# A four-layer graph kernel on 4096 nodes: queries of the first attention layer projected from ranked rows, energy and the Newton step taken off VectorE, and six mask tiles lent to that layer's ring

## The chip, the core and the metric

The kernel runs on one core of a Trainium2 chip, as one program. The metric is the device time in microseconds of one execution, beside which the span of the profiled execution is given (first to last instruction).

## What is computed

The reference chains four graph layers over x (4096 x 256, fp32) and one symmetric adjacency matrix with about five neighbours a node, each with a residual and a layer norm:

```python
x = _layernorm(x + L0(x))   # relu([x W_self + b, (mask @ x / deg) W_nb + b] W_comb + b)
x = _layernorm(x + L1(x))   # 8 heads: att = (Q K^T) * s + (Q we + be), masked; hard = (att == max) / 8; hard @ V
x = _layernorm(x + L2(x))   # softmax(Q K^T / 16, masked) @ V @ Wo + bo
x = _layernorm(x + L3(x))   # relu(x w_self^T + (adj @ x[:, 0]) * sum(w_neigh))
```

## The kernel before

A tile is 128 nodes (`P`); there are `T` = 32 of them. The order on each engine is written out by hand; engines wait for each other by semaphores, and each engine works its list in order.

**Setup and aggregation (`a_gpsimd`, `a_sync`, `a_tensor`, `a_scalar`, `a_vector`).** GpSimd loads the 32 adjacency tiles as int32 and lets the DMA cast them to fp8 (`s_adj`). TensorE makes one pass per tile, `a` = 0 to 31: 32 matmuls of 128x512 (L476). Between them, at fixed places `c` in the pass, it puts other work: `pack` (L399, 32 matmuls of nine columns that turn a mask tile into words), `turn` and `project` of tile a-2 (L430; L441 and L443: K, then Q and V, of the normed row x1), and `own` (L422). There is a pack per pass and two in passes 6, 12, 18 and 24, since `packs_of(a)` has to be through by pass 26. VectorE's round is `post(a-1)` (L691 to L714: residual, moments, and a Newton step that refines ScalarE's square root L515), `energy(a-2)` (L721: K scaled plus the energy weights), and `lists` of each packed tile (L628 to L682: the up to 16 neighbours of each node). A pack needs the words of the one before taken over by `lists` (L651). After the last list come `classes` and `ranks`, which sort the nodes by degree; `turn` of tile `LISTED` = 26 waits for them. Rows x1|Q and K|V of each node are stored to `rows1`.

**Handover.** GpSimd writes the ranked table (`make_table`, L292) and reads it back, `clear` sets half of the region to zero (L301), and it waits until all rows are stored.

**First attention layer (`first_layer`).** Over ranked tiles with `CAPS[t]` neighbours each (15 falling to 1), GpSimd gathers one row pair of the node itself and `CAPS[t]` rows K|V (L1098) into a ring of 27 slots, whose places `placed` sets ahead; a tile may be gathered once TensorE has summed the last tile that lay there (`summed`). ScalarE copies the gathered query to PSUM (L1210), VectorE forms products, maxima and picks (L1260, L1303, L1322), and TensorE sums them (L1175, L1177), turns and projects for the next layer (L1185, L1191).

**Second attention layer (`second_layer`).** The same with a ring of 40 smaller slots: gathers (L1098), then a scatter of the tile five back (L1381), all on GpSimd's queue. **Last layer**: TensorE multiplies all mask tiles once more (L1655), and rows go out.

## Time and profile before

| | us |
|---|---|
| runs | 1098.71, 1102.24, 1102.58 (median 1102.24) |
| profiled execution | 1102.47, its span 1100.7 |
| aggregation, passes 3 to 26 | 83.3 to 390 |
| ranks to first gather | 410 to 474.7 |
| first attention layer | 474.7 to 748.5 |
| second attention layer | 748.5 to 997 |
| last layer | 997 to 1100.7 |

The two layers in the middle are cut where GpSimd issues the first gather of each. A stage is worth what its last wait is worth, so the stages are read one by one.

### The profile page before, as it was taken

How to read it: one execution, taken by the hardware profiler on the slowest of the kernel's cores; microseconds unless marked ns; L12 is line 12 of the kernel's file. 1: busy time of each engine (PE TensorE's matmuls, PEld its weight loads, DVE VectorE, ACT ScalarE, POOL GpSimd, SP SyncE). 2: the span in 40 equal slices, each digit the busy share in tenths (PEclk: the TensorE clock that was granted, in tenths of full speed). 3: DMA queues.
4: the chain of work that ended last, by engine and by line, in shares of the span. 5: the costliest groups of instructions: out<-in, count | busy, mean ns of one | idle time of the engine just before them, and what ended most of it. 6: DMA issues, size and time to landing. Idle time of an engine off the chain costs nothing. (4 is left out here: it accounts for less than half of the span.)

```text
span 1100.7 us, 14568 instructions
## 1 busy us (share of the span) xinstructions
PE 809.8 (74%) x4320; PEld 522.6 (47%) x4320; DVE 724.4 (66%) x2386; ACT 287.8 (26%) x744; POOL 423.5 (38%) x429
## 2 busy tenths in 40 slices
PE   6989899899899969724346777773576667761974
PEld 5745455455455435413235555552464445540653
DVE  4688887887888882308468888980555656661375
ACT  0511111121111112100002222231454344431275
POOL 0400000000000007553577777726777777750000
PEclk9999999999999999956678898996788888895987
DMA  9676776766775113343678898964444444425012
GB/s 273 64 93 119 113 108 115 103 111 119 110 108 99 50 60 92 90 151 97 175 214 254 258 286 281 312 202 131 121 131 126 126 140 135 151 80 173 1 57 95
DMA packets 77084, 151.97 MB, mean 138 GB/s; under 512 B 12945, under 2 KB 41619, under 8 KB 77008
## 3 DMA queue, kind: packets, MB, share of 16 engines
q0 software_dynamic: 30336, 92.21, 39.2%
q1 hardware_dynamic: 46672, 58.87, 15.8%
q8 instruction: 34, 0.56, 0.2%
q14 instruction: 42, 0.34, 0.1%
HBM read 171.69 MB, written 34.77 MB: 188 GB/s over the span
## 5 line engine op out<-in xcount | busy, mean ns | idle before, releaser
L476 PE MATMUL ps<-s_region,s_adj 128*128 128x512 f16 x1024 | 250.0, 389 | 0.0
L1098 POOL DMA_INDIRECT s_region<-rows,s_region x175 | 175.3, 1002 | 85.1 <-issue 60.8
L1098 POOL DMA_INDIRECT s_region<-x,s_region x143 | 147.7, 1033 | 65.8 <-issue 42.1
L476 PEld LDWEIGHTS ps<-s_region,s_adj 128*128 128x128 fp8e4 x1024 | 99.9, 100 | 119.4 <-issue 28.1
L1411 PE MATMUL ps<-s_region,s_cf 128*128 128x256 f32 x350 | 105.6, 463 | 57.0 <-ACT s_region L1443 56.9
L1469 DVE CUSTOM_DVE_ANT_0 ps<-s_region 128x256 f32<-128x256 f32 x175 | 69.1, 458 | 93.9 <-DMA s_region<-x,s_region 93.5
L271 POOL DMA_DIRECT2D s_adj<-in_adj_tiles x32 | 17.3, 540 | 291.0 <-PE ps L399 260.2
L1411 PEld LDWEIGHTS ps<-s_region,s_cf 128*128 128x128 f32 x350 | 77.6, 232 | 83.0 <-ACT s_region L1443 53.8
L1177 PE MATMUL ps<-s_region,s_cf 128*128 128x256 f32 x350 | 96.5, 433 | 0.0
L1260 DVE TENSOR_TENSOR s_region<-s_region,ps 128x1024 f32<-128x1024 f32 (+8 forms) x32 | 51.5, 1611 | 61.6 <-DMA s_region<-rows,s_region 61.6
L1175 PE MATMUL ps<-s_region,s_cf 128*128 128x256 f32 x64 | 25.4, 483 | 89.7 <-DVE s_region L1322 89.7
L1177 PEld LDWEIGHTS ps<-s_region,s_cf 128*128 128x128 f32 x350 | 78.7, 225 | 14.6
L1443 ACT ACTIVATE s_region<-s_region 128x256 f32<-128x256 f32 x175 | 73.3, 496 | 1.0
L443 PE MATMUL ps<-s_weights,s_region 128*128 128x512 f32 x128 | 62.9, 615 | 0.0
L1175 PEld LDWEIGHTS ps<-s_region,s_cf 128*128 128x128 f32 x64 | 11.0, 210 | 101.1 <-DVE s_region L1322 71.1
L515 ACT ACTIVATE s_stat<-s_stat 128x1 f32<-128x1 f32 x32 | 6.5, 203 | 191.1 <-DVE s_stat L706 191.1
L1322 DVE TENSOR_TENSOR s_region<-s_region,ps 128x1024 f32<-128x1024 f32 (+8 forms) x32 | 51.6, 1612 | 1.1
L1303 DVE TENSOR_REDUCE s_region<-s_region 128x32 f32<-128x1024 f32 (+8 forms) x32 | 51.0, 1594 | 0.1
L1191 PE MATMUL ps<-s_weights,s_comb 128*128 128x256 f32 x128 | 38.1, 422 | 15.1 <-ACT s_comb L1228 15.1
L1423 PE MATMUL ps<-s_weights,s_region 128*128 128x256 f32 x128 | 37.4, 416 | 15.2 <-ACT s_region L1447 15.2
L1678 PE MATMUL ps<-s_weights,s_region 128*128 128x256 f32 x128 | 39.0, 431 | 11.2 <-ACT s_region L1725 10.8
L399 PE MATMUL ps<-s_packb,s_adj 128*128 128x9 bf16 x1024 | 30.3, 167 | 20.6 <-DVEq L651 20.4
(216 smaller groups left out, 1355.3 us busy)
## 6 DMA issues: line engine op xcount, KB each, us to landing
s_adj<-in_adj_tiles POOLq DMA_DIRECT2D x32, 512.0 KB, 8.1
rows<-s_region SPq DMA_DIRECT2D x32, 264.0 KB, 2.1
s_region<-in_xx SPq DMA_DIRECT2D x32, 256.0 KB, 3.0
rows<-s_region SPq DMA_DIRECT2D x32, 256.0 KB, 2.4
s_region<-yst SPq DMA_DIRECT2D x4, 1032.0 KB, 9.0
s_adj<-in_xT SPq DMA_DIRECT2D x4, 1024.0 KB, 9.4
x<-s_comb SPq DMA_DIRECT2D x32, 128.0 KB, 4.1
q<-s_weights SPq DMA_DIRECT2D x32, 128.0 KB, 4.2
```

The source lines that it names most:

```text
L443: mm = pe.matmul(BANK_QV, x1T[:, k * P:(k + 1) * P], wqkv[:, k, D:3 * D], start=(k == 0), stop=(k == KD - 1))
L476: mm = pe.matmul(BANK_A[a % 2], adj8[:, a, c, :], xp[:, c, :], start=(c == 0), stop=(c == T - 1))
L1098: pool.indirect_dma_start(out=out_ap, out_offset=None, in_=src, in_offset=bass.IndirectOffsetOnAxis(ap=idx, axis=0), bounds_check=last, oo ...
L1177: mm = pe.matmul(bank, ident, block[:, 1 + k, D:2 * D], start=False, stop=(k == CAPS[t]))
L1191: mm = pe.matmul(ps[:, 0, D:2 * D], turnt[:, k * P:(k + 1) * P], w_both[:, k, :], start=(k == 0), stop=(k == KD - 1))
L1260: dve.tensor_tensor(keys, keys, q, ALU.mult).then_inc(S["multiplied"], 1)
L1303: front(dve.tensor_reduce(lg3, block[:, 1:, 0:D].rearrange("p s (h n) -> p s h n", n=HD), AX.X, ALU.add))
L1322: dve.tensor_tensor(values, values, pk3.rearrange("p s (h o) -> p s h o", o=1).to_broadcast([P, n, H, HD]), ALU.mult).then_inc(S["picked"], 1)
L1411: mm = pe.matmul(bank, ident, block[:, k, :], start=(k == 0), stop=(k == CAPS[t]))
L1443: act.activation(block[:, k, :], block[:, k, :], ACT.Copy, scale=p[:, k:k + 1]).then_inc(S["weighed"], 1)
L1469: ins = dve.tensor_tensor_reduce(spare, block[:, k, :], qb[t % LANES], 1.0, 0.0, ALU.mult, ALU.add, lg[t % 2][:, k:k + 1])
L1678: mm = pe.matmul(bank, x3T[v][:, k * P:(k + 1) * P], w3s[:, k, :], start=(k == 0), stop=(k == KD - 1))
```

## The change

It does four things. (1) In the aggregation Q is no longer projected: one 512-wide product gives K|V, and a bf16 matmul with the energy weights in three parts (`we3`, made once at setup) adds the energy to K, in place of `energy` on VectorE. (2) The Newton step goes to ScalarE as six small rows after its square root; in `lists` two copies are left out. The ranks' counts get a bank of their own, so `turn` no longer waits for them, and `pack` moves from place 0 to 4 and `project` from 5 to 6. (3) In the first layer TensorE turns the gathered x of each tile (`turn_own`) and projects the query (`ask`); ScalarE copies the turned x in between. (4) The last six mask tiles, free after the aggregation, are cleared by a second memset on GpSimd and lent to the first layer's ring, which is then 27 slots plus a part of 11.6; `placed2` chooses between the two. GpSimd loads these mask tiles again in the second layer, at tiles 6 to 11, and the last layer waits for them.

```diff
-RING1 = 27
+WHOLE = 2 * ROW
+RING1 = 27 * ROW
...
+def placed2(sizes, ring, spare):
+
+    owner, at, out = [None] * (ring + spare), [0, ring], []
+    ends = [ring, ring + spare]
+    for t, n in enumerate(sizes):
+        best = None
+        for k in range(2):
+            a = at[k] if at[k] + n <= ends[k] else (0, ring)[k]
+            if a + n > ends[k]:
+                continue
+            taken = max([-1] + [o for o in owner[a:a + n] if o is not None])
+            if best is None or taken < best[0]:
+                best = (taken, a, k)
+        taken, a, k = best
+        out.append((a, taken if taken >= 0 else None))
+        owner[a:a + n] = [t] * n
+        at[k] = a + n
+    return out
 
 
...
+SPARED = 6
+SPARE1 = SPARED * N // 4
+PLACE1 = placed2([(c + 2) * ROW for c in CAPS], RING1, SPARE1)
...
-        r1, kv1 = own1[:, 0:ROW], own1[:, ROW:2 * ROW]
+        kv1, r1 = own1[:, 0:ROW], own1[:, ROW:2 * ROW]
...
+            pool.memset(adj8[:, T - SPARED:T, :, :].rearrange("p t c i -> p (t c i)").bitcast(F32), 0.0)
             pool.memset(carve(CLEAR, CLEAR), 0.0).then_inc(s["cleared"], 1)
...
-                sp.wait_ge(s["qv_ready"], t + 1)
                 sp.wait_ge(s["x1_ready"], t + 1)
-                sp.dma_start(rows(r1, t), row1[t % 2]).then_inc(st_out[t % 2], 16)
-                sp.wait_ge(s["k_ready"], t + 1)
-                sp.dma_start(rows(kv1, t)[:, 0:2 * D], kvr1[t % 2]).then_inc(st_out[t % 2], 16)
+                sp.wait_ge(s["kv_ready"], t + 1)
+                sp.dma_start(rows(r1, t), row1[t % 2][:, 0:ROW]).then_inc(st_out[t % 2], 16)
+                sp.dma_start(rows(kv1, t)[:, 0:2 * D], row1[t % 2][:, D:3 * D]).then_inc(st_out[t % 2], 16)
 
...
-                if t == LISTED:
-                    pe.wait_ge(s["ranked"], 2)
...
-                    pe.wait_ge(s["k_ready"], t)
-                    pe.wait_ge(s["qv_ready"], t)
-                for k in range(KD):
-                    pe.matmul(BANK_K[:, 0:D], x1T[:, k * P:(k + 1) * P], wqkv[:, k, 0:D], start=(k == 0), stop=(k == KD - 1))
-                for k in range(KD):
-                    mm = pe.matmul(BANK_QV, x1T[:, k * P:(k + 1) * P], wqkv[:, k, D:3 * D], start=(k == 0), stop=(k == KD - 1))
-                mm.then_inc(s["qkv_done"], 1)
+                    pe.wait_ge(s["kv_ready"], t)
+                else:
+                    pe.wait_ge(s["setup"], 5)
+                pe.matmul(BANK_KV, x1T[:, 0:P], wkv[:, 0, :], start=True, stop=False)
+                pe.matmul(BANK_KV[:, 0:D], onesb, we3, start=False, stop=False)
+                pe.matmul(BANK_KV, x1T[:, P:2 * P], wkv[:, 1, :], start=False, stop=True).then_inc(s["kv_done"], 1)
 
...
-                pe.wait_ge(s["x1T_ready"], LISTED)
-                pe.matmul(BANK_X, upperb, cls, start=True, stop=True)
+                pe.matmul(BANK_R, upperb, cls, start=True, stop=True)
...
-                    if c == 0 and packs and a:
+                    if c == 4 and packs and a:
...
-                    if a >= 2 and c == 5:
+                    if a >= 2 and c == 6:
...
-                act.wait_ge(s["moments"], 2 * t + 1)
-                act.activation(RSTD[u], RSTD[u], ACT.Sqrt).then_inc(s["rstd_ready"], 1)
-                act.wait_ge(s["moments"], 2 * t + 2)
+                r, w, tmp, nm = RSTD[u], NEWT[u], TMP[u], NMEAN[u]
+                act.wait_ge(s["moments"], t + 1)
+                st(act.activation(r, r, ACT.Sqrt))
+                st.wait()
+                st(act.activation(tmp, r, ACT.Copy, scale=r))
+                st.wait()
+                st(act.activation(tmp, tmp, ACT.Copy, scale=w))
+                st.wait()
+                st(act.activation(tmp, tmp, ACT.Copy, bias=1.5, scale=-0.5))
+                st.wait()
+                st(act.activation(r, r, ACT.Copy, scale=tmp))
+                st.wait()
+                st(act.activation(nm, MV[u][:, 0:1], ACT.Copy, scale=r))
+                st.wait()
+                st(act.activation(nm, nm, ACT.Copy, scale=-1.0))
+                st.wait()
                 if t >= 2:
                     act.wait_ge(st_out[u], 32 * (t // 2))
-                act.activation(row1[u][:, 0:D], yb[u], ACT.Identity, bias=NEWT[u], scale=RSTD[u]).then_inc(s["x1_ready"], 1)
...
-                act.wait_ge(s["qkv_done"], t + 1)
-                act.activation(row1[u][:, D:2 * D], BANK_QV[:, 0:D], ACT.Copy)
-                act.activation(kvr1[u][:, D:2 * D], BANK_QV[:, D:2 * D], ACT.Copy, scale=1.0 / H).then_inc(s["qv_ready"], 1)
+                act.wait_ge(s["kv_done"], t + 1)
+                act.activation(row1[u][:, D:2 * D], BANK_KV[:, 0:D], ACT.Copy, scale=SCALE1)
+                act.activation(row1[u][:, 2 * D:3 * D], BANK_KV[:, D:2 * D], ACT.Copy, scale=1.0 / H).then_inc(s["kv_ready"], 1)
...
-                st(dve.tensor_copy(kgrpf, kgrp))
-                st.wait()
-                st(dve.tensor_tensor(node, kgrpf.rearrange("p (s o) -> p s o", o=1).to_broadcast([P, SLOTS, WORD]),
+                st.wait()
+                st(dve.tensor_tensor(node, kgrp.rearrange("p (s o) -> p s o", o=1).to_broadcast([P, SLOTS, WORD]),
                                      cf[:, C_BIT:C_BIT + WORD].rearrange("p (o b) -> p o b", o=1).to_broadcast([P, SLOTS, WORD]), ALU.add))
                 st.wait()
                 st(dve.scalar_tensor_tensor(out=key[1], in0=key[0].bitcast(I32), scalar=0.0, in1=key[1],
                                             op0=ALU.is_gt, op1=ALU.mult))
                 st.wait()
-                top16(n16, key[1], key[0])
-                st(dve.tensor_copy(listf[:, t, :], n16))
...
-                dve.wait_ge(s["rstd_ready"], t + 1)
-                st(dve.tensor_scalar(w, w, r, r, ALU.mult, ALU.mult))
-                st.wait()
-                st(dve.tensor_scalar(w, w, -0.5, 1.5, ALU.mult, ALU.add))
-                st.wait()
-                st(dve.tensor_tensor(r, r, w, ALU.mult))
-                st.wait()
-                dve.scalar_tensor_tensor(out=w, in0=MV[:, 0:1], scalar=-1.0, in1=r, op0=ALU.mult, op1=ALU.mult).then_inc(s["moments"], 1)
-
-            def energy(t):
-                u = t % 2
-                dve.wait_ge(s["qkv_done"], t + 1)
-                if t >= 2:
-                    dve.wait_ge(st_out[u], 32 * (t // 2))
-                dve.scalar_tensor_tensor(out=kvr1[u][:, 0:D], in0=BANK_K[:, 0:D], scalar=SCALE1, in1=web[:, :],
-                                         op0=ALU.mult, op1=ALU.add).then_inc(s["k_ready"], 1)
 
...
+            st(dve.tensor_scalar(full, web[:, :], float(HD) ** 0.5, None, ALU.mult))
+            st.wait()
+            in_rows(we3)
+            st.wait()
+            dve.sem_inc(s["setup"], 1)
...
-                if a >= 2:
-                    energy(a - 2)
...
-                at, n = PLACE1[t][0], CAPS[t] + 2
-                return ring1[:, at:at + n, :]
+                at, n = PLACE1[t][0], (CAPS[t] + 1) * ROW
+                return ring_at(at + n, D), ring_at(at, n).rearrange("p (s n) -> p s n", n=ROW)
+
+            spared = adj8[:, T - SPARED:T, :, :].rearrange("p t c i -> p (t c i)").bitcast(F32)
+
+            def ring_at(at, n):
+
+                return carve(at, n) if at < RING1 else spared[:, at - RING1:at - RING1 + n]
 
...
+                    gather(pool, ring_at(at + CAPS[t] * ROW, WHOLE), own1, tabw[:, t, 2 * SLOTS:2 * SLOTS + 1], N - 1, lane(S, "own_in", t), False)
                     for k in range(CAPS[t]):
-                        gather(pool, block[:, 2 + k, :], rows1, tabw[:, t, k:k + 1], 2 * N - 1, lane(S, "kv_in", t), True)
+                        gather(pool, block[:, k, :], rows1, tabw[:, t, k:k + 1], 2 * N - 1, lane(S, "kv_in", t), True)
...
+                def turn_own(t):
+                    pe.wait_ge(lane(S, "own_in", t), 16 * (t // LANES) + 16)
+                    for k in range(KD):
+                        mm = pe.transpose(ps[:, 1, k * P:(k + 1) * P], block_of(t)[0][:, k * P:(k + 1) * P], ident)
+                    mm.then_inc(S["own_turned"], 1)
+
+                def ask(t):
+                    pe.wait_ge(S["ownT_ready"], t + 1)
+                    for k in range(KD):
+                        mm = pe.matmul(asked(t), ownT[:, k * P:(k + 1) * P], wq1[:, k, :], start=(k == 0), stop=(k == KD - 1))
+                    mm.then_inc(S["queried"], 1)
+
+                turn_own(0)
+                ask(0)
                 for t in range(T + 4):
+                    if t + 1 < T:
+                        assert PLACE1[t + 1][1] is None or PLACE1[t + 1][1] < t
+                        turn_own(t + 1)
                     if t >= 4:
                         project(t - 4)
+                    if t + 1 < T:
+                        ask(t + 1)
                     if t < T:
                         total(t)
                     if 3 <= t < T + 3:
                         turn(t - 3)
 
...
-                def query(t):
-
-                    act.wait_ge(lane(S, "own_in", t), 16 * (t // LANES) + 16)
-                    if t >= 2:
-                        act.wait_ge(S["multiplied"], t - 1)
-                    act.activation(ps[:, 4 + t % 2, 0:D], block_of(t)[:, 0, D:2 * D], ACT.Copy).then_inc(S["queried"], 1)
+                def own_turned(t):
+
+                    act.wait_ge(S["own_turned"], t + 1)
+                    if t:
+                        act.wait_ge(S["queried"], t)
+                    act.activation(ownT, ps[:, 1, 0:D], ACT.Copy).then_inc(S["ownT_ready"], 1)
...
+                    if 6 <= t < 6 + SPARED:
+                        load_mask(pool, T - SPARED + t - 6)
...
+                pe.wait_ge(u3["mask_in"], 16 * SPARED)
...
```

TensorE in the aggregation, a pass with one pack at place 0, before (`s_packb` is the pack, `s_weights` K and then Q|V):

```order
L399 MATMUL ps<-s_packb,s_adj 128x9 x32
L476 MATMUL ps<-s_region,s_adj 128x512 x2
L430 MATMUL ps<-s_cf,s_region 128x128 x2
L476 MATMUL ps<-s_region,s_adj 128x512 x3
L441 MATMUL ps<-s_weights,s_region 128x256 x2
L443 MATMUL ps<-s_weights,s_region 128x512 x2
L476 MATMUL ps<-s_region,s_adj 128x512 x7
```

The same pass now:

```order
L451 MATMUL ps<-s_cf,s_region 128x128 x2
L495 MATMUL ps<-s_region,s_adj 128x512 x2
L422 MATMUL ps<-s_packb,s_adj 128x9 x32
L495 MATMUL ps<-s_region,s_adj 128x512 x2
L462 MATMUL ps<-s_weights,s_region 128x512
L463 MATMUL ps<-s_region 128x256
L464 MATMUL ps<-s_weights,s_region 128x512
```

The two 256-wide fp32 matmuls have gone, one of bf16 has come, and the pack stands behind `turn`.

TensorE in the first layer, one tile with five slots, before (sum of the tile, turn, projection for the next layer):

```order
L1175 MATMUL ps<-s_region,s_cf 128x256
L1177 MATMUL ps<-s_region,s_cf 128x256 x5
L1185 MATMUL ps<-s_cf,s_comb 128x128 x2
L1191 MATMUL ps<-s_weights,s_comb 128x256 x2
```

And now, where L1246 is `turn_own` and L1252 is `ask`:

```order
L1226 MATMUL ps<-s_region,s_cf 128x256 x5
L1234 MATMUL ps<-s_cf,s_comb 128x128 x2
L1246 MATMUL ps<-s_cf,s_adj 128x128 x2
L1240 MATMUL ps<-s_biasb,s_comb 128x256
L1240 MATMUL ps<-s_web,s_comb 128x256
L1252 MATMUL ps<-s_weights 128x256 x2
L1224 MATMUL ps<-s_region,s_cf 128x256
```

Two transposes and two 256-wide fp32 matmuls are added per tile, and stand ahead of the sum of the tile.

GpSimd's queue in the handover and in the second layer, now (L1136 are gathers, L1455 scatters, L1459 mask tiles):

```order
L318 DMA s_region<-table 128x32x40
L323 MEMSET s_adj 128x6144
L324 MEMSET s_region 128x4096
L1136 DMA s_region<-rows,s_region 128x1056
```

and at two tiles of the second layer:

```order
L1136 DMA s_region<-x,s_region 128x256 x6
L1455 DMA yst<-s_region 4096x258
L1459 DMA s_adj<-in_adj_tiles 128x4096
L1136 DMA s_region<-x,s_region 128x256 x6
L1455 DMA yst<-s_region 4096x258
L1459 DMA s_adj<-in_adj_tiles 128x4096
```

Before, neither the row of L323 nor those of L1459 were there.

## Rows read from the trace of the kernel before

**Rows 1.** Busy time by stage: start:end, length, engines, TensorE clock, DMA share, GB/s

```profile
83.30:390.00 306.70, 289.33 (x2021) 159.04 (x2018) 247.59 (x904) 52.90 (x144) 12.68 (x24) 0.98 0.63 104
...
474.70:534.00 59.30, 17.31 (x62) 13.88 (x62) 22.72 (x14) 1.65 (x4) 35.04 (x35) 0.62 0.51 147
...
621.00:737.50 116.50, 88.73 (x350) 65.47 (x351) 106.60 (x263) 33.18 (x95) 80.23 (x81) 0.94 0.86 275
...
817.50:868.00 50.50, 35.38 (x126) 26.02 (x124) 27.73 (x132) 20.99 (x58) 38.92 (x39) 0.86 0.43 129
```

**Rows 2.** Waits in 83.3 to 390: who for whom, sum, times, longest

```profile
PE ps L399 <- DVEq L651: 17.2, 9, 3.1
```

**Rows 3.** Timeline of VectorE, one round: start, length, row

```profile
188.12 0.48 DVE L691 SCALAR_TENSOR_TENSOR s_region<-ps,s_rdlow,s_region 128x256 f32<-128x256 f32 x1
...
190.72 0.16 DVE L706 RECIPROCAL s_stat<-s_stat 128x1 f32<-128x1 f32 x1
...
192.27 0.18 DVE L640 TENSOR_REDUCE s_stat<-ps 128x1 f32<-128x32 f32 x1
...
196.86 0.18 DVE L673 CAST s_region<-s_region 128x16 f32<-128x16 int32 x1
...
199.80 0.17 DVE L682 COPY s_listf<-s_stat 128x16 f32<-128x16 f32 x1
199.90 0.48 DVE L691 SCALAR_TENSOR_TENSOR s_region<-ps,s_rdlow,s_region 128x256 f32<-128x256 f32 x1
```

**Rows 4.** Timeline of TensorE in three passes

```profile
172.88 1.12 PE L441 MATMUL ps<-s_weights,s_region 128*128 128x256 f32 x4
173.84 1.88 PE L443 MATMUL ps<-s_weights,s_region 128*128 128x512 f32 x4
175.55 1.67 PE L476 MATMUL ps<-s_region,s_adj 128*128 128x512 f16 x7
...
182.53 0.94 PE L399 MATMUL ps<-s_packb,s_adj 128*128 128x9 bf16 x32
...
194.10 0.94 PE L399 MATMUL ps<-s_packb,s_adj 128*128 128x9 bf16 x32
...
423.43 0.38 PE L430 MATMUL ps<-s_cf,s_region 128*128 128x128 f32 x2
```

**Rows 5.** Timeline of ScalarE, the square root of one tile

```profile
202.69 0.20 ACT L515 ACTIVATE s_stat<-s_stat 128x1 f32<-128x1 f32 x1 [6.55 <-DVE s_stat L706]
```

**Rows 6.** Timeline of VectorE, first and last of the nine rows for `bias3`

```profile
18.24 0.42 DVE L574 TENSOR_TENSOR s_region<-ps,s_biasb 128x256 f32<-128x256 f32 x1 [1.46 <-PE ps L370]
...
21.20 0.48 DVE L588 SCALAR_TENSOR_TENSOR s_region<-s_region,s_cf 128x256 bf16<-128x256 bf16 x1
```

**Rows 7.** Timeline of GpSimd, handover and first wait for the ring

```profile
410.18 1.72 POOL L288 DMA_DIRECT2D rows<-s_listf  x1 [71.72 <-DVEq L764]
...
462.02 3.51 POOL L301 MEMSET s_region<- 128x4096 f32 x1 [5.19 <-DMA s_region<-table]
474.71 1.10 POOL L1098 DMA_INDIRECT s_region<-rows,s_region  x1 [9.18 <-issue]
...
521.30 1.01 POOL L1098 DMA_INDIRECT s_region<-rows,s_region  x1 [14.19 <-PE ps L1177]
```

**Rows 8.** Timeline of TensorE, the turn that waits for the ranks

```profile
410.03 0.66 PE L430 MATMUL ps<-s_cf,s_region 128*128 128x128 f32 x2 [6.42 <-DVEq L764]
```

**Rows 9.** Groups by line, GpSimd, 474 to 1000: busy, mean ns, idle before

```profile
L1098 POOL DMA_INDIRECT s_region<-rows,s_region x175 | 175.3, 1002 | 85.1 <-issue 60.8 <-PE ps L1177 24.0 <-DVE s_region L1260 0.3
L1098 POOL DMA_INDIRECT s_region<-x,s_region x143 | 147.7, 1033 | 65.8 <-issue 42.1 <-DMA x<-s_comb 22.5 <-DVE s_region L1493 0.9
```

**Rows 10.** DMA queues, 100 to 300: packets, MB, share of 16 engines

```profile
q0 software_dynamic: 2682, 9.74, 53.1%
```

**Rows 11.** The mask loads' line: length in ns, and time to landing

```profile
L271 POOL DMA_DIRECT2D s_adj<-in_adj_tiles x32: 528/528/770, 18.3 to 337.9; - x32
...
DMA to landing us min/median/max: 7.7/8.1/23.8
```

More of the change, by code:

```diff
@@ L159, in build_program @@
         a0 += 1024
-        row1 = [carve(a0 + ROW * u, ROW) for u in range(2)]
-        a0 += 2 * ROW
-        kvr1 = [carve(a0 + 2 * D * u, 2 * D) for u in range(2)]
-        a0 += 4 * D
+        row1 = [carve(a0 + 3 * D * u, 3 * D) for u in range(2)]
+        a0 += 6 * D
         key = [carve(a0 + 256 * k, 256) for k in range(2)]
@@ L548, in a_vector @@
             st(dve.tensor_copy(gword, cf[:, C_GROUP:C_GROUP + WORDS]))
-            for u in range(2):
-                st(dve.memset(row1[u][:, 2 * D:ROW], 0.0))
             st(dve.tensor_scalar(absent[:, :], diag[:, :], 0.0, -98.0, ALU.is_equal, ALU.mult))
@@ L770, in a_vector @@
                 st(dve.tensor_copy(web[:, h * HD:(h + 1) * HD], web[:, 0:HD]))
+            st.wait()
+            st(dve.tensor_scalar(full, web[:, :], float(HD) ** 0.5, None, ALU.mult))
+            st.wait()
+            in_rows(we3)
+            st.wait()
+            dve.sem_inc(s["setup"], 1)
             lists(0)
@@ L855, in tensor @@
                     for k in range(KD):
-                        mm = pe.transpose(ps[:, 0, k * P:(k + 1) * P], d_own[:, D + k * P:D + (k + 1) * P], ident)
+                        at = own_width - D + k * P
+                        mm = pe.transpose(ps[:, 0, k * P:(k + 1) * P], d_own[:, at:at + P], ident)
                     mm.then_inc(L["turned_q"], 1)
-                    pe.wait_ge(L["qT"], t + 1)
+                    if hardmax:
+                        pe.wait_ge(L["qT"], t * 2 + 1)
+                        pe.sem_inc(paced, 1)
+                        for j in range(KD):
+                            for k in range(KD):
+                                mm = pe.matmul(ps[:, 0, j * P:(j + 1) * P], d_wq[:, k, j * P:(j + 1) * P], d_xT[:, k * P:(k + 1) * P],
+                                               start=(k == 0), stop=(k == KD - 1))
+                        mm.then_inc(L["turned_q"], 1)
+                    pe.wait_ge(L["qT"], t * (2 if hardmax else 1) + (2 if hardmax else 1))
                     pe.sem_inc(paced, 1)
@@ L1076, in build_program @@
         w_right = weights[:, KD * D:2 * KD * D].rearrange("p (k n) -> p k n", k=KD)
-        w_both = weights[:, 2 * KD * D:3 * KD * D].rearrange("p (k n) -> p k n", k=KD)
+        both1 = [biasb[:, :], web[:, :]]
+        both2 = [weights[:, (2 * KD + k) * D:(2 * KD + k + 1) * D] for k in range(KD)]
         tabf = tabw[:, 0:T, :].bitcast(F32)
@@ L1125, in first_layer, with asked, pick_of @@
             bn1 = [stat2[:, 0:6], stat2[:, 40:46]]
-            pick = ps[:, 1, 0:SLOTS * H]
+            ownT = weights[:, 3 * D:4 * D]
+            def asked(t):
+                return ps[:, 4 + t % 2, 0:D]
+            def pick_of(t):
+                return ps[:, 4 + t % 2, D:D + SLOTS * H]
             Y_BANKS = (2, 3, 6, 7)
@@ L1169, in total @@
                 def total(t):
-                    block, bank = block_of(t), sums_of(t)
+                    (x, block), bank = block_of(t), sums_of(t)
                     pe.wait_ge(S["picked"], t + 1)
@@ L1251, in vector @@
                 dve.wait_ge(s["tab_in"], 32)
-                front(dve.tensor_scalar(negb, tabf[:, :, SLOTS:2 * SLOTS], beb[:, 0:1], None, ALU.add))
+                front(dve.tensor_scalar(negb[:, :, 0:SLOTS - 1], tabf[:, :, SLOTS + 1:2 * SLOTS], beb[:, 0:1], None, ALU.add))
+                front.wait()
+                for c in sorted(set(CAPS)):
+                    t0, g = CAPS.index(c), CAPS.count(c)
+                    front(dve.tensor_scalar(negb[:, t0:t0 + g, c:c + 1], absent[:, t0:t0 + g].rearrange("p (t o) -> p t o", o=1), 0.0, beb[:, 0:1],
+                                            ALU.mult, ALU.add))
+                front.wait()
                 def product(t):
                     n = CAPS[t] + 1
-                    keys = block_of(t)[:, 1:, 0:D]
-                    q = ps[:, 4 + t % 2, 0:D].rearrange("p (o n) -> p o n", o=1).to_broadcast([P, n, D])
+                    keys = block_of(t)[1][:, :, 0:D]
+                    q = asked(t).rearrange("p (o n) -> p o n", o=1).to_broadcast([P, n, D])
                     dve.wait_ge(lane(S, "kv_in", t), landed(t, lambda v: CAPS[v]))
@@ L1574, in _ @@
                 a_sync(sp)
-                either(sp, 0, s["k_ready"], T)
+                either(sp, 0, s["kv_ready"], T)
             @block.tensor
@@ L1579, in _ @@
                 a_tensor(pe)
-                either(pe, 1, s["qkv_done"], T)
+                either(pe, 1, s["kv_done"], T)
             @block.scalar
@@ L1584, in _ @@
                 a_scalar(act)
-                either(act, 2, s["qv_ready"], T)
+                either(act, 2, s["kv_ready"], T)
             @block.vector
```

121 lines of the change are left out of this document (67 added, 54 removed).

## The prediction, made before the change was run

> **What bounds the kernel now.** I read the stages first [rows 1]. In the aggregation stage (83.3 to 390 us) TensorE is busy 289 of 307 us and VectorE 248, so either could set the pace. The timeline of VectorE decides it [rows 3]: `post` starts at 188.12, the lists of the next tile at 192.27, and the next `post` at 199.90, with no row between that waits for longer than a semaphore. Its round is 11.78 us here, and it is in step with TensorE, whose packs start 11.57 us apart (182.53 and 194.10, [rows 4]). The waits show who is late: nine packs of TensorE waited 17.2 us in sum for VectorE to free the bank of words, 3.1 us at worst [rows 2]. So the stage has two engines within 2% of each other, and VectorE is the later.
>
> From the ranks on, GpSimd is the chain. It starts on the table at 410.18, has it back at 462.02, clears half of the region, and waits 9.18 us for the last rows to be stored before the first gather at 474.71 [rows 7]. In the first attention layer its 175 gathers take 1.00 us each and 0.30 between them; 24.0 us more are waits for TensorE's sum of an older tile, that is for room in the ring [rows 9]. VectorE, busy 23 of 59 us at the layer's start and 107 of 116 at its end [rows 1], is slower than the gathers only on the small tiles. In the second layer the 143 gathers stand 1.3 us apart again [rows 9], so what is put on that queue is paid.
>
> **The change, term by term.**
>
> *Aggregation, VectorE.* From the end of the reciprocal (190.72 + 0.16) to the first row of the lists (192.27) are 1.39 us: the wait for ScalarE's root, four small rows and `energy`. All leave VectorE; about 0.07 of gap stays, so a `post` is 1.32 us shorter [rows 3]. In `lists` one cast goes (0.18 and its gap, 0.2) and the last copy (199.80 to 199.90, 0.1): 0.3 us. Between the first list and the ranks lie 27 posts and 32 lists: 27 x 1.32 + 32 x 0.3 = 45.2 us. Against it stands the new setup ahead of the first list, nine rows like the nine that made `bias3` (18.24 to 21.20 + 0.48, 3.44 us [rows 6]), 3.5 us on the path. Net -41.7.
>
> *Aggregation, TensorE.* The K product and the QV product take 172.88 to 175.55, 2.67 us, of which QV 1.71 [rows 4]. Now one 512-wide pair (1.71) and one bf16 row of 256 columns, for which I take 0.2. That saves 0.75 per pass, so a pass with one pack needs 11.57 - 0.75 = 10.8 and one with two about 0.9 more (a pack is 0.94, [rows 4]). The 24 passes from 83.3 to 390 then need 20 x 10.8 + 4 x 11.7 = 263 us on TensorE; on VectorE 306.7 - 24 x 1.32 - 28 x 0.3 = 266.6. VectorE still decides, by 4 us, and the 41.7 stand.
>
> *ScalarE's chain.* A root is 0.20 us [rows 5]. Six more of its size with a dependence between them are no row of this trace: not under 0.20 each, and I take 0.24, the step of VectorE's small rows. x1 then comes 7 x 0.24 = 1.7 us after the reciprocal, where it came after 1.2. Behind it on ScalarE waits `projections`, and TensorE's `turn` needs x1. `turn` stands a full pass later, about 5 us after x1 is there, so this costs nothing in steady passes; if VectorE lags by a full double pass it is up to 0.5 us in each of four, inside the range.
>
> *Handover.* From 410.18 to the first gather were 64.5 us [rows 7]. TensorE's path in it loses the 6.42 us wait for the ranks [rows 8], 0.75 in each of four passes, and at least 0.75 at the end: 54.4 are left. GpSimd's own path was 51.84 to the first memset and 3.51 in it; the new memset of 6144 columns is 3.51 x 6144 / 4096 = 5.3, and 0.4 to the first gather: 61.1. GpSimd's is the longer now, so the handover shrinks by 3.4 only, and the memset of the lent tiles is paid in full.
>
> *First layer, ring.* Placed by `placed2`, tile 2 lies in the lent tiles and waits for nobody, tile 3 waits for tile 0, tile 4 and 5 for tile 1, and later ones for tiles four back or more. Tile 3 is asked for after 16 + 9 + 9 gathers of 1.305, at +44.4 us; tile 0 was summed just before 521.30, at +46.6 [rows 7]. One wait of 2.2 us is left of 24.0, of which five ordinary gaps of 0.3 come back: -20.3. Against it, TensorE gets two transposes (0.38, [rows 4]) and two 256-wide fp32 matmuls (0.96, the K product) per tile. In the last stretch, 621 to 737.5 with 19 tiles, it is busy 88.7 us [rows 1]; 19 x 1.34 = 25.5 more make 114, over VectorE's 106.6. Where tiles have three or four slots TensorE's chain becomes the longer one by some tenths per tile. I take +2 (0 to +8). Net -18.3.
>
> *Second layer, mask tiles.* Six reloads stand between the gathers. A reload's row is 0.53 us [rows 11] and its gap 0.3: 6 x 0.83 = +5.0. In the stretch 817.5 to 868, which holds them, VectorE is busy 27.7 of 50.5 us [rows 1], so nothing hides it. DMA: a mask tile is 0.524 MB; 9.74 MB took 53.1% of 200 us, 5.7 us of all engines per tile [rows 10]. Six are 34 us beside 0.43 x 50.5 = 22 us [rows 1], 56 in 55.5: just full, and GpSimd looks at results only four tiles later.
> By the Trainium skill (DMA: Bandwidth & Descriptors, SWDGE vs HWDGE vs iDMA) GpSimd has a single queue whose rings are drained in order, so a gather issued behind a mask tile waits for it. Row 11 agrees as far as it goes: with four mask tiles in flight one landed after 23.8 us where 8.1 is the median. By the rule the layer would be DMA-bound there; that is the second case below.
>
> *Sum.* -41.7 - 3.4 - 18.3 + 5.0 = -58.4, on the profiled execution's 1102.47 us, which is within 0.03% of the median, 1102.24. Forecast 1044 us.
>
> **Rivals.**
> 1. *All terms as above*, 0.58: 1044, own range 1036 to 1052.
> 2. *The reloads clog GpSimd's queue.* For it: [rows 10, 11], the stretch is full. Against: it holds for six tiles, VectorE idles 45% there and can catch up. If each tile's gathers come later by 2 to 3 us more and this is handed on: +12 to +18, 1056 to 1062. 0.15.
> 3. *The ring's gain doesn't arrive*, since TensorE or the DMA queues (share 0.86 in the last stretch [rows 1]) take the place of the ring: -18.3 becomes about -5, 1057. 0.11.
> 4. *VectorE and TensorE don't overlap so well* in the aggregation, both being within 2%; a stall of 0.4 us per pass, ten in all: 1054. 0.09 (this overlaps the own range of 1).
> 5. *Slower.* Each reload holds what stands behind it as long as the worst landing, 23.8 us, in place of 5.7. Without the second layer the gain is 63.4 us; at 10.6 us per reload it is used up. At 23.8 the kernel takes 1102.5 - 63.4 + 6 x 23.8 = 1182. Against: in the aggregation they landed in 8.1 us beside other traffic. 0.02.
> 6. *It does less than it says*: the ring has its room, but ScalarE's chain holds `turn` in every pass. It would need 1.1 us per small row to lengthen the pass at all (5 us of slack and 0.75 us won by TensorE, over 7 rows is 0.8), against 0.20 [rows 5]. Then the aggregation keeps its old pace: 1102.5 - 16.7 = 1086. 0.03.
> The rest, 0.02, is for less than 1034.
>
> **How the numbers follow.** From the cases: low 1033 (reloads at half price, memset partly hidden, five us of luck in the layers), high 1061, which leaves out the upper end of case 2 and cases 5 and 6. A difference of 0.5% (5.5 us) is about what these measurements tell from none. Only case 5 is slower, and hardly any falls within 0.5%: 0.95 faster, 0.02 same, 0.03 slower.
>
> **What would show it.** After the change: packs of single passes 10.8 us apart or a little more, and 24 passes in about 267; the table started near 368; two memsets of 5.3 and 3.5 us ending just before the first gather, near 430; one wait of about 2 us for the ring and no other; the second layer's first gather some 255 us after the first layer's; six direct DMAs of 0.5 us in the second layer, and this 5 us longer. Wrong if the packs still wait for VectorE by microseconds, if rows of ScalarE's chain take 0.4 us and more, if products in the first layer wait for TensorE, or if gathers land later than 5 us behind the reloads.

## The result: 1045 us, 5.1% less than before

| | us |
|---|---|
| changed, 4 runs | 1042.33 to 1049.03, median 1045.37 |
| before, beside them | 1098.71 to 1102.58, median 1102.01 |
| ratio | 0.9487, 95% interval 0.9465 to 0.9509 |
| profiled execution of the changed kernel | 1049.03, its span 1047.2 |

Later, on another chip, the changed kernel gave 1045.03 (six runs), ratio 0.9477 (0.9453 to 0.9501). The profiled execution is the slowest of the four. By stage, from the two profiles (cut at the start of the third pass's ScalarE row, the start of the table, the first gather of each layer, and the last scatter):

| stage | before | after | difference | predicted |
|---|---|---|---|---|
| start, to pass 3 | 83.3 | 89.3 | +6.0 | +3.5 |
| pass 3 to the table | 326.9 | 280.3 | -46.5 | -45.2 |
| table to first gather | 64.5 | 61.9 | -2.6 | -3.4 |
| first attention layer | 273.7 | 257.1 | -16.7 | -18.3 |
| second, to the last scatter | 239.8 | 244.9 | +5.1 | +5.0 |

The rest, from the start of the last scatter to the end of the span, took 112.5 before and 113.8 after, where the prediction had no difference. In all profiles it lay between 110.6 and 112.9 where GpSimd loads no mask tiles between the second layer's gathers, and between 112.2 and 114.5 where it does. 0.8 us of that is the way from the last scatter to VectorE's next memset (9.2 us without such loads, 10.05 with six); the rest of it stays open.

**The aggregation.** Its middle passes, as in [rows 1]:

```profile
89.00:353.00 264.00, 261.83 (x1955) 142.59 (x1954) 210.65 (x723) 89.92 (x289) 12.74 (x24) 1.00 0.71 119
```

24 passes take 264 us where they took 307. VectorE at the seam of two rounds (compare [rows 3]):

```profile
100.56 0.48 DVE L724 SCALAR_TENSOR_TENSOR s_region<-ps,s_rdlow,s_region 128x256 f32<-128x256 f32 x1 [1.36 <-ACT s_region L526]
...
103.16 0.16 DVE L739 RECIPROCAL s_stat<-s_stat 128x1 f32<-128x1 f32 x1
103.24 0.17 DVE L675 TENSOR_REDUCE s_stat<-ps 128x1 f32<-128x32 f32 x1
...
111.29 0.48 DVE L724 SCALAR_TENSOR_TENSOR s_region<-ps,s_rdlow,s_region 128x256 f32<-128x256 f32 x1 [0.70 <-ACT s_region L526]
```

The lists now begin 0.08 us after the start of the reciprocal, where it was 1.55 us: a post is 1.47 us shorter. The round is 10.73 us, of which 0.70 is a wait for the pass: 10.03 of work. TensorE in the same pass, against [rows 4]:

```profile
100.81 0.95 PE L422 MATMUL ps<-s_packb,s_adj 128*128 128x9 bf16 x32
...
102.05 1.02 PE L462 MATMUL ps<-s_weights,s_region 128*128 128x512 f32 x2
102.91 0.27 PE L463 MATMUL ps<-s_region 128*128 128x256 bf16 x1
103.01 1.02 PE L464 MATMUL ps<-s_weights,s_region 128*128 128x512 f32 x2
103.88 1.46 PE L495 MATMUL ps<-s_region,s_adj 128*128 128x512 f16 x6
...
111.54 0.92 PE L422 MATMUL ps<-s_packb,s_adj 128*128 128x9 bf16 x31
```

Packs are 10.73 apart; the projection takes 102.05 to 103.88, 1.83, where K, Q and V took 2.67. In three single passes up to 122 us VectorE waits like this (1.36, 0.70 and 1.37 us). The first pass with two packs puts it behind, and from there to 353 us it waits for no other engine, in single passes either. TensorE has no wait for the words any more, but its `turn` waits for x1 behind each pass with two packs (89 to 353 us: sum, times, longest):

```profile
PE ps L451 <- ACT s_region L552: 2.2, 4, 1.1
```

ScalarE's chain, of which [rows 5] had one row:

```profile
103.35 0.20 ACT L536 ACTIVATE s_stat<-s_stat 128x1 f32<-128x1 f32 x1 [2.39 <-DVE s_stat L739]
103.59 0.29 ACT L538 ACTIVATE s_stat<-s_stat 128x1 f32<-128x1 f32 x1
...
105.37 0.60 ACT L552 ACTIVATE s_region<-s_region,s_stat 128x256 f32<-128x256 f32 x1
```

Seven rows in 2.02 us, 0.29 each; in this pass `turn` comes at 110.89, long after.

**Handover, GpSimd**, against [rows 7]:

```profile
369.60 1.72 POOL L310 DMA_DIRECT2D rows<-s_listf  x1 [58.12 <-DVEq L781]
...
421.54 5.22 POOL L323 MEMSET s_adj<- 128x6144 f32 x1 [5.25 <-DMA s_region<-table]
426.70 3.77 POOL L324 MEMSET s_region<- 128x4096 f32 x1
431.49 1.10 POOL L1136 DMA_INDIRECT s_region<-rows,s_region  x1 [1.02 <-issue]
```

The 9.18 us before the first gather are 1.02 now, and the memset of the lent tiles stands in full.

**The layers.** Groups of GpSimd from 431 to 935, as [rows 9]:

```profile
L1136 POOL DMA_INDIRECT s_region<-x,s_region x143 | 150.2, 1050 | 69.4 <-issue 42.4 <-DMA x<-s_comb 26.2 <-DVE s_region L1572 0.9
L1136 POOL DMA_INDIRECT s_region<-rows,s_region x133 | 133.6, 1004 | 43.4 <-issue 40.3 <-PE ps L1226 2.5 <-PE ps L1252 0.3
```

One wait for the ring, 2.5 us, in place of 24.0. (42 more gathers of the first layer go to the lent tiles and make a group of their own; none waits for a sum.) In the second layer the gathers wait for nothing new. At the end of the first one, VectorE's products of the last tiles:

```profile
665.37 0.95 DVE L1334 TENSOR_TENSOR s_adj<-s_adj,ps 128x768 f32<-128x768 f32 x1 [0.68 <-PE ps L1252]
...
670.00 0.69 DVE L1334 TENSOR_TENSOR s_region<-s_region,ps 128x512 f32<-128x512 f32 x1
...
674.54 0.69 DVE L1334 TENSOR_TENSOR s_region<-s_region,ps 128x512 f32<-128x512 f32 x1 [1.51 <-PE ps L1252]
```

The first and the last of them wait for `ask`. The last product comes 13.1 us after the last gather (661.40); before it was 9.45 (725.00 to 734.45).

### The profile page after: what moved, and what is told of

The parts are those of the page before. It is cut to its first block and busy times, and to the rows that moved or that the text cites. A ratio compares the mean times of both kernels' runs of the same rounds, so it can differ in the third digit from the quotient of the medians.

```text
span 1047.2 us, 14762 instructions
## 1 busy us (share of the span) xinstructions
PE 801.8 (77%) x4416; PEld 530.0 (51%) x4416; DVE 692.3 (66%) x2178; ACT 338.7 (32%) x938; POOL 435.6 (42%) x436
## 3 DMA queue, kind: packets, MB, share of 16 engines
HBM read 184.28 MB, written 34.77 MB: 209 GB/s over the span
## 5 line engine op out<-in xcount | busy, mean ns | idle before, releaser
L495 PE MATMUL ps<-s_region,s_adj 128*128 128x512 f16 x1024 | 244.2, 382 | 0.0
L1136 POOL DMA_INDIRECT s_region<-x,s_region x143 | 150.2, 1050 | 69.4 <-issue 42.4
L1490 PE MATMUL ps<-s_region,s_cf 128*128 128x256 f32 x350 | 104.0, 457 | 63.5 <-ACT s_region L1522 63.5
L1136 POOL DMA_INDIRECT s_region<-rows,s_region x133 | 133.6, 1004 | 43.4 <-issue 40.3
L1490 PEld LDWEIGHTS ps<-s_region,s_cf 128*128 128x128 f32 x350 | 75.9, 228 | 90.3 <-ACT s_region L1522 62.7
L1226 PE MATMUL ps<-s_region,s_cf 128*128 128x256 f32 x266 | 68.6, 412 | 0.0
L1334 DVE TENSOR_TENSOR s_region<-s_region,ps 128x1280 f32<-128x1280 f32 (+8 forms) x24 | 39.1, 1631 | 39.0 <-DMA s_region<-rows,s_region 36.8
L1226 PEld LDWEIGHTS ps<-s_region,s_cf 128*128 128x128 f32 x266 | 55.9, 210 | 9.3
L1759 PE MATMUL ps<-s_weights,s_region 128*128 128x256 f32 x128 | 40.7, 447 | 11.2 <-ACT s_region L1806 10.6
L1136 POOL DMA_INDIRECT s_adj<-rows,s_region x42 | 42.2, 1004 | 12.8 <-issue 12.5
L526 ACT ACTIVATE s_region<-ps,s_rdeg 128x256 f32<-128x256 f32 x32 | 15.2, 474 | 76.8 <-issue 62.5
L1396 DVE TENSOR_TENSOR s_region<-s_region,ps 128x1280 f32<-128x1280 f32 (+8 forms) x24 | 39.2, 1632 | 0.8
L1455 POOL DMA_INDIRECT yst<-s_region x32 | 32.9, 1028 | 15.8 <-issue 7.9
L1377 DVE TENSOR_REDUCE s_region<-s_region 128x40 f32<-128x1280 f32 (+8 forms) x24 | 38.7, 1614 | 0.1
L1296 ACT ACTIVATE s_comb<-ps 128x256 f32<-128x256 f32 x32 | 12.3, 384 | 78.6 <-PE ps L1234 74.2
L1224 PE MATMUL ps<-s_region,s_cf 128*128 128x256 f32 x48 | 17.1, 439 | 26.8 <-DVE s_region L1396 26.7
## 6 DMA issues: line engine op xcount, KB each, us to landing
rows<-s_region SPq DMA_DIRECT2D x32, 264.0 KB, 2.5
```

Source lines behind the costliest of these rows:

```text
L495: mm = pe.matmul(BANK_A[a % 2], adj8[:, a, c, :], xp[:, c, :], start=(c == 0), stop=(c == T - 1))
L1136: pool.indirect_dma_start(out=out_ap, out_offset=None, in_=src, in_offset=bass.IndirectOffsetOnAxis(ap=idx, axis=0), bounds_check=last, oo ...
L1226: mm = pe.matmul(bank, ident, block[:, k, D:2 * D], start=False, stop=(k == CAPS[t]))
L1334: dve.tensor_tensor(keys, keys, q, ALU.mult).then_inc(S["multiplied"], 1)
L1377: front(dve.tensor_reduce(lg3, block[:, :, 0:D].rearrange("p s (h n) -> p s h n", n=HD), AX.X, ALU.add))
L1396: dve.tensor_tensor(values, values, pk3.rearrange("p s (h o) -> p s h o", o=1).to_broadcast([P, n, H, HD]), ALU.mult).then_inc(S["picked"], 1)
```

## The experiments

Stages are cut as in the table; "start" is the time to pass 3.

**1. Newton step back on VectorE.**

```diff
-                st(act.activation(tmp, r, ACT.Copy, scale=r))
...
+                dve.wait_ge(s["rstd_ready"], t + 1)
+                st(dve.tensor_scalar(w, w, r, r, ALU.mult, ALU.mult))
...
```

> The changed kernel with the Newton step back on VectorE (four small rows and the wait for the root, 1.0 us per post), all else as changed. Theory A (VectorE still paces the aggregation, as the prediction had it): 27 x 1.0 = +27 us, the 24 middle passes at 263.7 + 24 = 288, kernel about 1072. Theory B (TensorE paces it now, busy 261.8 of 264 us, with VectorE 0.5 us a pass behind): single passes 10.73 become 11.2, +0.5 each, the double ones +1.0, the middle passes about 278, kernel about 1061. Theory C (TensorE paces with more than 1 us to spare): no change, 1045.

1072.67 us, ratio 0.9744 (0.9711 to 0.9777). Pass 3 to the table: 309.8 against 280.3, +29.5, or 1.13 for each of the 26 posts there. The handover and the layers moved by about 1 us at most; the start was 84.1 and not 89.3, within its run-to-run spread (experiment 6). TensorE waits for the words again, 12.9 us in four waits between 100 and 340:

```profile
PE ps L422 <- DVEq L674: 12.9, 4, 4.6
```

Theory A. A microsecond of VectorE is still paid in full; the busy 261.8 of 264 of TensorE had suggested otherwise.

**2. Energy matmul left out** (L463; the energy is missing from the first layer's scores).

```diff
-                pe.matmul(BANK_KV[:, 0:D], onesb, we3, start=False, stop=False)
```

> The changed kernel without the bf16 matmul that adds the energy to K (the energy is left out of the first layer's scores). Theory A (TensorE paces the aggregation now): each of some 24 passes is shorter by the 0.21 us that this row takes, about 5 us in all, single passes 10.5. Theory B (VectorE paces it): the passes keep 10.7 us.

```profile
107.50 1.02 PE L462 MATMUL ps<-s_weights,s_region 128*128 128x512 f32 x2
108.35 1.02 PE L463 MATMUL ps<-s_weights,s_region 128*128 128x512 f32 x2
109.21 1.46 PE L494 MATMUL ps<-s_region,s_adj 128*128 128x512 f16 x6
```

The projection takes 1.71 instead of 1.83, a single pass 10.62 instead of 10.73, so the row is worth 0.11, not 0.21. And yet pass 3 to the table is 280.12 against 280.34 (1043.44 us, one run): what TensorE gains in single passes it loses behind those with two packs, where its waits for x1 grow from 2.2 to 3.5 us and two packs wait for the words, 0.7 us. Neither theory in its plain form: the engines are level, with VectorE the one that sets the mean.

**3. Ring of 27 slots alone**, with no second memset and no reloads.

```diff
-PLACE1 = placed2([(c + 2) * ROW for c in CAPS], RING1, SPARE1)
+PLACE1 = placed([(c + 2) * ROW for c in CAPS], RING1)
```

> The changed kernel with the ring of 27 slots alone: no lent mask tiles, no second memset, no reloads, everything else as changed. Theory A (terms add up): first attention layer back to about 277 us from first gather to first gather (257.1 + 20.3), handover 61.9 - 5.2 = 56.7, or 55 if TensorE's path of 54.4 is already the longer, second layer back to 239.8; in sum +20.3 - 5.2 - 5.1 = +10 us, about 1055.5. Theory B (the ring gives less than its waits, because TensorE's extra rows take their place): first layer only about +5 to +10, so the kernel is 0 to 5 us faster than the changed one without the lent tiles.

1057.21 us, ratio 0.9593 (0.9564 to 0.9622): Theory A. First layer 279.1, handover 56.2, second layer 241.5. The lent tiles give 22.0 us there and cost 5.7 and 3.3. GpSimd waits for sums nine times:

```profile
POOL s_region L1135 <- PE ps L1225: 27.6, 9, 15.3
```

Against the kernel before (273.7, same ring) the layer is 5.3 longer: that is the price of projecting the query in it, where the prediction had 2. 2.1 of it lies between the first and the last gather, with the waits for sums at 27.6 us where they were 24.0, and 3.3 behind the last gather.

**4. No `turn_own` and no `ask` from the 14th tile on** (those tiles score with an older query).

```diff
...
+                    if t >= 13:
+                        pe.sem_inc(S["queried"], 1)
+                        return
```

> The changed kernel in which TensorE leaves out, from the 14th tile of the first layer on, the two transposes of the gathered x and the two matmuls of its query (the scores of those tiles use an older query); ScalarE's copies and all waits stay. Theory A (the tail is longer because TensorE's chain is the longer one there): the lag from the last gather to the last product, 12.1 us, falls back to about 8.5, the first layer by about 3.7 us. Theory B (the tail is longer because gathers now come sooner and the DMA queues or VectorE are the limit): no change, or under 1 us.

```profile
658.58 1.00 POOL L1136 DMA_INDIRECT s_region<-rows,s_region  x1 [0.30 <-issue]
```

```profile
669.35 0.68 DVE L1340 TENSOR_TENSOR s_region<-s_region,ps 128x512 f32<-128x512 f32 x1
```

The last product comes 10.8 us after the last gather, not 13.1, and the layer takes 255.1 (1042.81 us, one run). (The 12.1 expected for it was counted from the end of that gather.) So 2.4 of the 3.7 us are TensorE's four extra matmuls; 1.3 stay open.

**5. Lent memset on VectorE; then GpSimd's own memset in its wait for the table as well.**

```diff
+            dve.memset(adj8[:, T - SPARED:T, :, :].rearrange("p t c i -> p (t c i)").bitcast(F32), 0.0).then_inc(s["cleared"], 1)
...
+            pool.wait_ge(s["agg_done"], T)
+            pool.memset(carve(CLEAR, CLEAR), 0.0).then_inc(s["cleared"], 1)
             pool.wait_ge(s["tab_in"], 32)
```

> The changed kernel with the memset of the lent tiles on VectorE, behind its own memset, where it idles until the table is back. Theory A (GpSimd's queue is the chain of the handover, the memset is paid in full): first gather 5.2 us earlier behind the table's start, 61.9 becomes 56.7; kernel 1040. Theory B (the path over TensorE and the last row stores is just behind, 54.4 by the prediction but never seen): the gain stops at where the rows are stored, anywhere between 0 and 5.2 us; then GpSimd's wait ahead of the first gather grows from 1.0 us.

> The lent tiles are cleared by VectorE, and GpSimd's own memset stands in its wait for the table instead of behind it, all else as changed. Theory A (GpSimd's queue is still the chain of the handover): 61.9 - 5.6 - 3.8 = 52.5 us from the table's start to the first gather. Theory B (the path over TensorE and the last row stores, put at 54.4 us, is next): about 54.5, and GpSimd's wait ahead of the first gather is for a row store. Kernel 1045 - 7.4 = about 1038 by B, 1036 by A.

The first: handover 56.3 (61.9), 1037.50 us, ratio 0.9422 (0.9389 to 0.9455), of which the profile gives 5.6 to the handover; the profiled run also had an early start (84.1), of which experiment 6 tells. The second: 54.2, 1038.76 us, 0.9433 (0.9412 to 0.9454). Its further 2.1 us of handover are seen in the profile alone: the two ratios don't differ, and its profiled run started late (89.2). The second one's GpSimd and SyncE, and who waited for that row store (us, times):

```profile
414.50 1.76 POOL L318 DMA_DIRECT2D s_region<-table  x1 [2.26 <-issue]
416.25 3.53 POOL L320 MEMSET s_region<- 128x4096 f32 x1
423.78 1.10 POOL L1136 DMA_INDIRECT s_region<-rows,s_region  x1 [4.01 <-issue]
```

```profile
420.17 0.43 SPq L356 DMA_DIRECT2D rows<-s_region  x1
```

```profile
  POOL s_region L1136: 4.0, 1
```

GpSimd is free at 419.8 and waits to 423.8; the last row store is issued at 420.17 and such stores land in 3.0 us (median). So Theory A for the first 5.6 us and B behind it: the path over the row stores, put at 54.4 from [rows 7, 8], stands at 54.2.

**6. Setup of the energy weights among the remainders.**

```diff
...
+                if z in pieces:
+                    st.wait()
+                    pieces[z]()
...
```

> The changed kernel with the rows that make the three parts of the energy weights (and the seven copies ahead of them) spread over VectorE's waits among the sixteen remainders, instead of between the last remainder and the first lists. Theory A (the setup is paid at the start, and TensorE's idling behind it at a lower granted clock besides): the first list starts 4 to 5 us earlier and the table 5 to 6 us earlier, kernel about 1040. Theory B (the aggregation makes up for a late start, since VectorE has slack later): the start is earlier but the table is not by more than 2 us, kernel 1044.

1039.92 us, ratio 0.9437 (0.9400 to 0.9474). The changed kernel's VectorE and TensorE at the start:

```profile
50.48 0.75 DVE L657 SCALAR_TENSOR_TENSOR s_region<-ps,s_xscale,s_region 128x512 f32<-128x512 f32 x1 [0.98 <-ACT s_region L516]
...
56.14 0.19 DVE L675 TENSOR_REDUCE s_stat<-ps 128x1 f32<-128x32 f32 x1
```

```profile
57.61 0.94 PE L422 MATMUL ps<-s_packb,s_adj 128*128 128x9 bf16 x32 [3.46 <-DVEq L686]
...
75.85 0.69 PE L451 MATMUL ps<-s_cf,s_region 128*128 128x128 f32 x2 [3.00 <-ACT s_region L552]
...
78.89 1.91 PE L462 MATMUL ps<-s_weights,s_region 128*128 128x512 f32 x2
```

and with the setup hidden:

```profile
49.13 0.75 DVE L657 SCALAR_TENSOR_TENSOR s_region<-ps,s_xscale,s_region 128x512 f32<-128x512 f32 x1 [0.19 <-ACT s_region L516]
49.80 0.18 DVE L675 TENSOR_REDUCE s_stat<-ps 128x1 f32<-128x32 f32 x1
```

```profile
69.72 0.44 PE L451 MATMUL ps<-s_cf,s_region 128*128 128x128 f32 x2 [2.99 <-ACT s_region L552]
```

From the last remainder to the first list: 0.7 instead of 5.7 us (1.7 before the change). From there to pass 3 and the table nothing is made up: Theory A. Last remainder to pass 3 was 33.4 before, 38.8 after, 31.2 here. 4.0 of the 5.4 that the change adds are late lists; 1.4 are what a lower clock costs less what the shorter passes give. After TensorE's 3 us wait the mean granted clock from 76 to 84 us was 0.61, so that most of it ran at 1.2 GHz and not 2.4, and the projection at 78.89 took 1.91 us where its like takes 1.02. In the first profile of experiment 5 the same wait was followed by a clock of 1.00: from `turn` to pass 3 it took 10.6 us where the changed kernel took 13.4, so the clock costs 2.8, and last remainder to pass 3 took 35.9. The late lists do not make this wait: with the setup hidden it stands at 69.72, as long, and the clock behind it was 1.00 here and 0.72 (over 70 to 76 us) in experiment 10. So the way from the last remainder to pass 3 differs by about 3 us from one run to the next, and the last remainder itself came between 47.1 and 51.3 us.

**7. Reloads where GpSimd waits for the stores of x.**

```diff
+                pool.wait_ge(layer_sems[1]["summed"], 30)
+                for m in range(T - SPARED, T):
+                    load_mask(pool, m)
...
-                    if 6 <= t < 6 + SPARED:
-                        load_mask(pool, T - SPARED + t - 6)
```

> The changed kernel with the six mask reloads issued ahead of the second layer's first gather, where GpSimd waits 26.2 us for the rows of x to be stored, instead of between the gathers of tiles 6 to 11. Theory A (each reload costs its own 0.53 us and a gap on GpSimd's queue, 5.1 us in all, and its data nothing): second layer 244.9 becomes 239.8, kernel 1040. Theory B (the data, 34 us of all DMA engines, costs where it lies beside work that is waited for): the first gathers or the last stores of x behind them come up to 10 us later and the gain is gone.

1058.97 us, ratio 0.9609 (0.9580 to 0.9639): 14 us slower than the change. GpSimd:

```profile
670.26 3.31 POOL L1459 DMA_DIRECT2D s_adj<-in_adj_tiles  x6 [9.30 <-PE ps L1226]
706.76 1.05 POOL L1136 DMA_INDIRECT s_region<-x,s_region  x1 [33.20 <-DMA x<-s_comb]
```

and all engines in two stretches (columns as in [rows 1]):

```profile
675.00:685.00 10.00, 5.75 (x22) 3.47 (x22) 4.10 (x22) 3.30 (x9) 0.00 (x0) 1.00 1.05 122
685.00:695.00 10.00, 1.35 (x4) 0.89 (x5) 0.00 (x0) 1.33 (x3) 0.00 (x0) 0.52 1.04 124
```

```profile
DMA to landing us min/median/max: 8.6/20.2/32.1
```

The stores of x issued from 655 to 700 us, here and in the changed kernel:

```profile
x<-s_comb SPq DMA_DIRECT2D x8, 128.0 KB, 7.5
```

```profile
x<-s_comb SPq DMA_DIRECT2D x8, 128.0 KB, 1.9
```

The six tiles hold all DMA engines from 670 to about 706 us, 6 us each, at 122 GB/s in the first of the two stretches. The stores of x, on SyncE's queue, share those engines, and the second layer starts 19.2 us later. The layer itself takes 240.1, 4.8 less. My theory A had counted only the queue: an idle issuing engine is no idle DMA engine. Theory B, at twice its price.

**8. Twelve reloads, two at each of tiles 6 to 11.**

```diff
+                        load_mask(pool, T - 2 * SPARED + t - 6)
```

> The changed kernel with twelve mask tiles loaded in the second layer, two at each of tiles 6 to 11, instead of six (the further six load what is there already). Theory A (a reload costs its issue alone): +6 x 0.85 = +5.1 us in the second layer, 250. Theory B (their data clogs the queue, 5.7 us of all engines each; six just fit, twelve do not): 12 x 5.7 + 22 = 90 us of data in a stretch of some 60, so the gathers there land later and the second layer is 20 to 30 us longer than with six, not 5.

1063.37 us (one run), second layer 260.9, +16.0. Issues from 760 to 860 us, then the same of the changed kernel from 760 to 830 (KB each, median us to landing):

```profile
s_adj<-in_adj_tiles POOLq DMA_DIRECT2D x12, 512.0 KB, 18.7
s_region<-x,s_region POOLq DMA_INDIRECT x50, 13.8
```

```profile
s_adj<-in_adj_tiles POOLq DMA_DIRECT2D x6, 512.0 KB, 8.5
s_region<-x,s_region POOLq DMA_INDIRECT x42, 4.9
```

Of the 16 us 11 are gathers that land late: GpSimd then waited for results, 18.9 us in sum ahead of its scatters where 7.9 were. The other 5 are issue time, as Theory A had it. So rival 2 of the prediction is real, with twelve tiles and not with six, as the count of "just full" had it; its size was overrated in theory B (16 us, not 20 to 30).

**9. Masks kept as fp8 in DRAM and loaded back from SyncE's queue.**

```diff
...
+                        sp.dma_start(kept[m], adj8[:, T - SPARED + m, :, :].rearrange("p c i -> p (c i)")).then_inc(s["kept"], 16)
...
+                        sp.dma_start(adj8[:, T - SPARED + t - 6, :, :].rearrange("p c i -> p (c i)"), kept[t - 6]).then_inc(u3["mask_in"], 16)
```

> The six mask tiles are kept as fp8 in DRAM (stored from SP's queue in pass 26, where the DMA queues are nearly empty) and loaded back from SP's queue at tiles 6 to 11 of the second layer, 0.5 MB each without a cast, in place of GpSimd's casting loads. Theory A (the reload costs GpSimd's queue its issue time, 3.3 to 4.8 us, and the cast makes it slow): the second layer takes 240 to 241.5 us instead of 244.9, a tile lands in 3 to 4 us instead of 9 or more, kernel 1041. Theory B (moving 0.5 MB costs the gathers the same whoever moves it): no change in the second layer, 245.

```profile
s_adj<-kept SPq DMA_DIRECT2D x6, 512.0 KB, 5.2
s_region<-x,s_region POOLq DMA_INDIRECT x40, 3.3
```

Second layer 241.2 (244.9 and 244.6 in the two profiles of the changed kernel), gathers land in 3.3 us; 1042.64 us, ratio 0.9462 (0.9441 to 0.9483). Theory A, though a tile lands in 5.2 us and not in 3 to 4. Three things differ here at once: the queue, the cast, and the bytes read, for an int32 tile is four times an fp8 one (the changed kernel reads 184.28 MB from DRAM in all, the one before 171.69: 2.1 MB for each of the six tiles). Which of them the gathers feel is not separated.

**10. All together** (5 with both memsets, 6 and 9), beside the changed kernel itself.

> The changed kernel itself, once more on the chip of the three runs below, as their yardstick: 1045 us. The start up to the third pass scattered between 84 and 89 us over the runs so far, all later stages by under 1 us, so the span is expected between 1041 and 1047.

> Together: both memsets moved, the masks kept as fp8, and the setup of the energy weights among the remainders. If the parts add up: -7.4 (handover), -4 (second layer), -5 (start) from 1045 give about 1029 us; if the start's gain is part scatter, 1031. Other way round, the earlier first gathers would find TensorE's pair of weights for the next layer not yet done, which nothing in the first tiles waits for, so no loss is expected there.

1028.91 us, ratio 0.9340 (0.9319 to 0.9361), the changed kernel beside it 1045.03. Handover 54.3, second layer 239.7, last remainder to pass 3 32.5. Between the medians lie 16.1 us where the sum of the parts was 16.4. The parts add up; this version beats both kernels.

## Why the prediction was right, step by step

Forecast 1044, measured 1045.4 (median). Against the profiled execution, which took 1049.0, the forecast is 5.0 short: the start is 2.5 us longer than forecast, the handover 0.8, the first layer 1.6, the rest behind the last scatter 1.3, and the aggregation 1.3 shorter. The median is 3.7 below that execution. A start of 84.1 in place of 89.3, as other profiles have it, would be enough for that, but the other three runs have no profile, so this is not shown. That the median is hit within 1.4 us is in part luck.

- **VectorE's part**: 45.2 expected, 46.5 found between pass 3 and the table. Experiment 1 shows the Newton rows and their wait at 29.5 of it; 17.0 are left for `energy` and the two copies, which were not tried singly. The forecast counted from the first list on: that way is 45.1 shorter (358.6 to 313.5), or 48.0 where the clock did not fall behind the wait of experiment 6 (310.6, first profile of experiment 5). The sum took 1.32 us per post, from the end of the reciprocal; a post is 1.47 shorter, for the first row of the lists now starts before that end. "VectorE still decides, by 4 us" had the right engine and too wide a margin: 264.0 against 263 to 267 expected, and TensorE, busy 261.8 of them, has no more than 2.2 us of waits.
- **Setup**: put at 3.5. The lists came 4.0 later; last remainder to pass 3 grew by 2.5 to 5.4, by the run and its granted clock. I had not asked for a wait of `turn` at the start, nor for the clock behind it.
- **Handover**: -2.6 against -3.4. The queue of GpSimd was the longer path by 7.6 us (6.7 said), mostly because 1.02 us and not 0.4 lie between the last memset and the first gather; the path over the row stores stood at 54.2 (54.4 said).
- **Ring**: -20.3 said, 22.0 measured by itself. **Query on TensorE**: +2 said (0 to 8), 5.3 measured (experiment 3), 3.3 of it behind the last gather, where products wait for `ask`, which the prediction had named as a sign of being wrong; this is the step with the largest error of the layer. It was taken from busy time (114 us of TensorE against VectorE's 106.6), which does not show such waits. In the sum the layer was -16.7 against -18.3.
- **Mask tiles**: +5.0 said; +5.1 in the profiles, and 3.1 to 5.2 where other profiles are compared (244.6 and 244.9 for the changed kernel, 239.7 to 241.5 without casting loads between the gathers), with 0.8 more behind the last scatter. The rule quoted from the Trainium skill (DMA: Bandwidth & Descriptors, SWDGE vs HWDGE vs iDMA), that a gather waits for what is ahead of it, agrees in kind: gathers landed in 4.9 us instead of 2.9 with six tiles and 13.8 with twelve. It is not the whole of it: SyncE's loads of x, on another queue, landed in 4.6 us instead of 2.4 with six and 7.9 with twelve. The layer hid the late landings of six tiles and not those of twelve.
- Not met: rival 3, 4, 5 and 6, and rival 2 with six tiles. ScalarE's step was 0.29 where I took 0.24. `turn` waited for x1 behind each pass with two packs, 2.2 us in four waits, about the 0.5 in each that the prediction allowed; how much of it is ScalarE's step and how much VectorE's lag is not separated.

## What to carry to other kernels

Where two engines are level, busy time doesn't tell which one is paid for: give one of them a microsecond and look. Before work is moved into the idle time of an issuing engine, ask what its data will share with the transfer that ends this idle time. A setup row costs what waits for it. Behind a wait of TensorE, look at the granted clock of the rows that follow, in more than one profile.
